# A layer stack in one kernel: new order in the linear attention, expert groups finished three steps behind instead of two, all first expert layers on one side of TensorE

### Which function is being tuned?

```python
x = x + L0_attn(layernorm(x))          # 8 sequences x 512 tokens x 128
x = x + L0_ffn(layernorm(x))           # r = sigmoid(mix_r(x) @ W_r.T); r * (relu(mix_k(x) @ W_k.T)**2 @ W_v.T)
x = x + L1_attn(layernorm(x))          # below
x = x + L1_ffn(layernorm(x))           # below

def L1_attn(x):                        # linear attention, 16 heads of 8, chunks of 128
    h = layernorm(x, ln1_g, ln1_b)
    q, k, v = heads(h @ wq), heads(h @ wk), heads(h @ wv)
    for qc, kc, vc in chunks(q, k, v): # M carries the state from chunk to chunk
        y = M @ qc + (qc @ kc.T * tril) @ vc
        M = M + vc @ kc.T
    x = x + y @ wo
    h = layernorm(x, ln2_g, ln2_b)
    for l in range(3):
        h = gelu(h @ cms_w1[l] + cms_b1[l]) @ cms_w2[l] + cms_b2[l]
    return x + h

def inl(ctrl, x, v):
    a, b, g = split(ctrl, 3)
    v_next = sigmoid(a) * v - softplus(b) * (x - mu)
    return x + 0.1 * sigmoid(g) * v_next, v_next

def L1_ffn(x):                         # 4096 tokens, 8 experts, top 2, expert hidden 64
    top2 experts and weights w = route(x)
    v = 0
    for _ in range(2):                 # "it" = 1, 2
        ctx = [x, v]
        shared = inl(gelu(ctx @ sw1 + sb1) @ sw2 + sb2, x, v)
        routed = sum over the top 2 of w * inl(gelu(ctx @ w1[e] + b1[e]) @ w2[e] + b2[e], x, v)
        x, v = x + halt * (sw*shared + (1-sw)*routed - ...), likewise v
    return x0 + integration_weight * (gelu(x @ rw1 + rb1) @ rw2 + rb2)
```

### What was edited?

In the linear attention's loop TensorE makes the chunk's first product before the product with the carried state, and the three-ahead sequence's products one place earlier; VectorE mixes right behind the first chunk; ScalarE makes the gates before the scaled copy, GpSimd the square before the normed rows. The statistics are aggregated straight into their place, without a copy, outside of the first layer's loop. In the groups, element work, stores, returns and the end of the loop are three steps behind instead of two, the updates start one step later, five buffers hold b and tanh, and eight the slots. The first layer of all four tiles of an expert group is made into PSUM partitions 0 to 63, tile by tile, where before tiles 0 and 2 went to partitions 0 to 63 and tiles 1 and 3 to 64 to 127, in turn. The weights of the second layer are kept once (384 columns for each expert, rows 64 to 127 zero but for the bias) instead of twice.

```diff
@@ -168,11 +168,13 @@
-UPDATE_STEPS = (0, 1, 1, 2, 3, 4, 4, 5, 6, 6, 7, 8, 9, 10, 11, 11)
+UPDATE_STEPS = (0, 1, 1, 2, 3, 4, 4, 5, 6, 6, 7, 8, 9, 10, 10, 10)
 SOFT_TOP = 30.0
 SORT_N = 16
+BEHIND = 3
+HELD_G = BEHIND + 2
 UPDATES = {}
-for _ph, _at in ((0, 16), (1, 30), (2, 45)):
+for _ph, _at in ((0, 17), (1, 31), (2, 46)):
     for _m in range(HT):
@@ -371,11 +373,11 @@
         tx = cut(TEMP, 0)
-        XS = tx(7, TILES, 2 * P)
+        XS = tx(8, TILES, 2 * P)
         W1 = tx(4, TILES, 1 + 2 * EHID)
-        EW2 = tx(EXPERTS * 768)
-        TG = tx(4, TILES, 257)
-        BC = tx(4, TILES, P)
+        EW2 = tx(EXPERTS * 384)
+        TG = tx(HELD_G, TILES, 257)
+        BC = tx(HELD_G, TILES, P)
         AB = [tx(2, SEQ), LX[:, 0:2 * SEQ].rearrange("p (a b) -> p a b", a=2)]
@@ -521,13 +523,13 @@
             is_e = lambda g: 0 <= g < NG and GROUPS[g][0] == "E"
-            for s in range(-1, NG + 2):
+            for s in range(-1, NG + BEHIND):
                 if is_e(s + 5):
...
                         load_in(s + 5)
-                if is_e(s - 2) and by_slots(s - 2):
-                    store(s - 2)
+                if is_e(s - BEHIND) and by_slots(s - BEHIND):
+                    store(s - BEHIND)
                 for f in LATE_STARTS:
@@ -626,12 +628,12 @@
                         .then_inc(S["w_split"], 1)
+                if s is not None:
+                    b_square(s)
                 if t + 2 < NSEQ:
                     hn(t + 2, t % 2)
-                if s is not None:
-                    b_square(s)
-                    if s + 1 < NSEQ:
-                        b_norm(s + 1)
+                if s is not None and s + 1 < NSEQ:
+                    b_norm(s + 1)
@@ -752,9 +752,9 @@
                 gather(2, m)
-            for s in range(last_group(2) + 1, NG + 2):
-                if s - 2 > last_group(2) and GROUPS[s - 2][0] == "E":
-                    slots_back(s - 2)
+            for s in range(last_group(2) + 1, NG + BEHIND):
+                if s - BEHIND > last_group(2) and GROUPS[s - BEHIND][0] == "E":
+                    slots_back(s - BEHIND)
                 for ph, m in UPDATES.get(s, ()):
@@ -762,19 +762,20 @@
-            def all_stats(t, k, src, n, done, total=None):
-                total = done + t + 1 if total is None else total
-                read, done_tiles = S[f"st_a{done // NSEQ}"], S["st_b"]
+            def all_stats(t, k, src, n, done, looped=False):
+                read = S[f"st_a{done // NSEQ}"]
                 for j in range(TILES):
...
                 for j in range(TILES):
-                    last = dve.bn_aggr(mvt[:, k, j], stat[:, k, j])
-                last.then_inc(done_tiles, 1)
-                dve.wait_ge(done_tiles, total)
-                dve.tensor_copy(tiles(MV[:, n], t), mvt[:, k]).then_inc(S["st_c"], 1)
+                    last = dve.bn_aggr(mvt[:, k, j] if looped else MV[:, n, t * TILES + j], stat[:, k, j])
+                if looped:
+                    last.then_inc(S["st_b"], 1)
+                    dve.wait_ge(S["st_b"], t + 1)
+                    last = dve.tensor_copy(tiles(MV[:, n], t), mvt[:, k])
+                last.then_inc(S["st_c"], 1)
@@ -974,11 +975,11 @@
                 chunk(t, k, 0)
+                if s is not None:
+                    b_mix(s)
                 if t + 2 < NSEQ:
...
                 chunk(t, k, 1)
-                if s is not None:
-                    b_mix(s)
                 chunk(t, k, 2)
@@ -1173,23 +1174,23 @@
                 dve.wait_ge(S["p_q"], UNIT_AT[g] + u + 1)
-                dve.tensor_copy(BC[:, g % 4, q_tiles(g, u)], q_part(g, u, 0, P)).then_inc(S["v_b"], 1)
+                dve.tensor_copy(BC[:, g % HELD_G, q_tiles(g, u)], q_part(g, u, 0, P)).then_inc(S["v_b"], 1)
...
                 dve.wait_ge(S["v_b"], UNIT_AT[g + 1])
-                b = BC[:, g % 4].rearrange("p j d -> p (j d)")
+                b = BC[:, g % HELD_G].rearrange("p j d -> p (j d)")
                 dve.tensor_scalar(AB[g // 2 % 2][:, g % 2], b, SOFT_TOP, None, ALU.min).then_inc(S["v_ab"], 1)
...
                 kind, h, it, i = GROUPS[g]
-                e, t, b, uv = EXP_AT[g], HSEQ * h + i, BC[:, g % 4], UV[result_buffer(g)]
+                e, t, b, uv = EXP_AT[g], HSEQ * h + i, BC[:, g % HELD_G], UV[result_buffer(g)]
                 if kind == "E":
-                    y, w = [XS[:, e % 7, :, P * n:P * (n + 1)] for n in (0, 1)]
+                    y, w = [XS[:, e % 8, :, P * n:P * (n + 1)] for n in (0, 1)]
                 elif it == 1:
...
                     y, w = [tiles(YV2, t)[:, :, P * n:P * (n + 1)] for n in (0, 1)]
-                return b, uv[:, :, 0:P], uv[:, :, P:2 * P], y, w, TG[:, g % 4, :, 1:1 + P], TG[:, g % 4, :, 1 + P:1 + 2 * P]
+                return b, uv[:, :, 0:P], uv[:, :, P:2 * P], y, w, TG[:, g % HELD_G, :, 1:1 + P], TG[:, g % HELD_G, :, 1 + P:1 + 2 * P]
@@ -1276,17 +1277,17 @@
-            for s in range(NG + 2):
+            for s in range(NG + BEHIND):
                 if s < NG:
                     copy_b(s, 0)
-                if s >= 2:
-                    elements(s - 2)
+                if s >= BEHIND:
+                    elements(s - BEHIND)
                 if s < NG:
...
                     top_b(s)
-                if s >= 2:
-                    moved_on(s - 2)
+                if s >= BEHIND:
+                    moved_on(s - BEHIND)
                 for what, g in turn_steps(s)[1]:
@@ -1459,10 +1460,10 @@
                     b_copies(s)
+                if s is not None:
+                    b_gates(s)
                 if t + 2 < NSEQ:
                     x1(t + 2)
-                if s is not None:
-                    b_gates(s)
                 if t > 0:
@@ -1546,10 +1547,10 @@
                 act.wait_ge(S["v_b"], UNIT_AT[g] + u + 1)
-                need(act, S["v_el"], g - 3)
+                need(act, S["v_el"], g - HELD_G + 1)
                 a, z = (P, P + 1 + it * P) if kind == "S" else (P, P + it * P)
                 o = 0 if kind == "S" else 1
-                act.activation(TG[:, g % 4, q_tiles(g, u), o:o + z - a], q_part(g, u, a, z), ACT.Tanh, scale=0.5)\
+                act.activation(TG[:, g % HELD_G, q_tiles(g, u), o:o + z - a], q_part(g, u, a, z), ACT.Tanh, scale=0.5)\
                     .then_inc(S["a_t"], 1)
@@ -1561,9 +1562,8 @@
                     for j in range(TILES):
-                        half = slice(EHID * (j % 2), EHID * (j % 2 + 1))
-                        last = act.activation(hT[half, e % 3, P * j:P * (j + 1)], PS[half, bank, P * j:P * (j + 1)],
-                                              ACT.Gelu, bias=W1[half, e % 4, j, 0:1])
+                        last = act.activation(hT[0:EHID, e % 3, P * j:P * (j + 1)], PS[0:EHID, bank, P * j:P * (j + 1)],
+                                              ACT.Gelu, bias=W1[0:EHID, e % 4, j, 0:1])
                 else:
@@ -1860,15 +1860,15 @@
                     project(t + 1, 1 - k)
+                inside(t, k, 0)
                 earlier(t, k)
-                inside(t, k, 0)
                 if s is not None:
...
                 inside(t, k, 2)
-                inside(t, k, 3)
                 if s is not None:
                     b_products(s)
+                inside(t, k, 3)
                 if t > 0:
@@ -2036,7 +2036,7 @@
                         o = q_part(g, u, 0, n)[:, j - tl.start]
-                        last = pe.matmul(o, hT[:, e % 3, P * j:P * (j + 1)], EW2[:, 384 * (j % 2):][:, bass.ds(at[j], n)],
+                        last = pe.matmul(o, hT[:, e % 3, P * j:P * (j + 1)], EW2[:, bass.ds(at[j], n)],
                                          start=True, stop=True)
@@ -2052,12 +2052,11 @@
                     pe.wait_ge(WA[e % 4], 64 * (e // 4 + 1))
-                    for pair in (0, 2):
+                    for j in range(TILES):
+                        part = slice(P * j, P * (j + 1))
                         for a in range(it):
-                            for j in (pair, pair + 1):
-                                part, side = slice(P * j, P * (j + 1)), EHID * (j % 2)
-                                last = pe.matmul(PS[side:side + EHID, bank, part], W1[:, e % 4, j, 1 + EHID * a:1 + EHID * (a + 1)],
-                                                 xTs[:, x % 2, a, part], start=a == 0, stop=a == it - 1)
+                            last = pe.matmul(PS[0:EHID, bank, part], W1[:, e % 4, j, 1 + EHID * a:1 + EHID * (a + 1)],
+                                             xTs[:, x % 2, a, part], start=a == 0, stop=a == it - 1)
                 else:
...
```

More of the change, by code:

```diff
@@ L257, in build @@
         WL = sb("WL", [P, LATE_N])
-        KEEP_N, TEMP_N = 20400, 22600
+        KEEP_N, TEMP_N = 20400, 22300
         with nc.sbuf_tensor("KEEP_R", [P, KEEP_N], F32R) as KEEP_R, nc.sbuf_tensor("TEMP_R", [P, TEMP_N], F32R) as TEMP_R:
@@ L408, in build @@
         swc, hosw, nhosw, asw = so(1), so(1), so(1), so(1)
-        rf = EW2[:, 0:4 * SEQ].rearrange("p (a b) -> p a b", a=2)
```

(37 more changed lines are left out.)

### What did one profiled run look like?

How to read it: one execution, slowest core, us unless ns; L and a number is a source line. 1 busy time by engine, 2 the same in 40 slices (tenths; PEclk the granted TensorE clock), 3 DMA queues, 4 the chain that set the end, 5 groups by cost and what they waited for, 6 DMA issues and landing times. The chain is left out here.

```text
span 1031.8 us, 13381 instructions
## 1 busy us (share of the span) xinstructions
PE 794.2 (77%) x3976; PEld 552.4 (54%) x3976; DVE 687.7 (67%) x1653; ACT 583.6 (57%) x1034; POOL 492.4 (48%) x426
## 2 busy tenths in 40 slices
PE   7799997578888769888999748666675768776678
PEld 4488886344544436766777526444433444443344
DVE  6622334568888867466565589779855889696743
ACT  5744555445544227566766238966754787776622
POOL 1311202445454654314435765537774776567720
PEclk9899999799999979999999777878887899999688
DMA  9930000000000000000001523576656664642123
GB/s 346 425 96 2 0 1 1 1 1 1 0 1 1 1 0 1 1 1 1 1 1 32 179 80 110 189 185 170 212 176 210 187 204 145 203 122 87 51 79 103
DMA packets 75923, 92.92 MB, mean 90 GB/s; under 512 B 24032, under 2 KB 61920, under 8 KB 73808
## 3 DMA queue, kind: packets, MB, share of 16 engines
q1 hardware_dynamic: 65248, 65.87, 20.1%
q0 software_dynamic: 10464, 25.66, 7.9%
q10 hardware_dynamic: 144, 0.59, 0.2%
HBM read 45.95 MB, written 46.13 MB: 89 GB/s over the span
## 5 line engine op out<-in xcount | busy, mean ns | idle before, releaser
L737 POOL DMA_INDIRECT KEEP<-moved,small x96 | 101.8, 1060 | 76.7 <-issue 48.0
L2039 PE MATMUL PS<-TEMP,KEEP 128*128 x320 | 116.0, 505 | 19.3 <-ACT TEMP L1552 18.1
L659 POOL DMA_INDIRECT slots<-KEEP,small x96 | 102.9, 1072 | 46.8 <-issue 28.1
L1552 ACT ACTIVATE TEMP<-PS 128x512 f32<-128x512 f32 (+2 forms) x92 | 51.7, 562 | 111.6 <-DVE TEMP L1176 110.8
L2039 PEld LDWEIGHTS PS<-TEMP,KEEP 128*128 128x128 f32 x320 | 66.6, 223 | 47.0 <-issue 32.5
L2059 PE MATMUL PS<-KEEP,TEMP 128*64 128x128 f32 x480 | 40.3, 309 | 66.1 <-DVE KEEP L1258 35.0
L1913 PE MATMUL PS<-TEMP_R 128*128 128x512 f32 x288 | 78.5, 421 | 15.8 <-POOL TEMP_R L699 9.8
L605 POOL TENSOR_TENSOR KEEP<-KEEP 128x1024 f32<-128x1024 f32 x32 | 63.7, 2007 | 51.2 <-PE PS L1831 49.3
L2059 PEld LDWEIGHTS PS<-KEEP,TEMP 128*64 128x64 f32 x480 | 29.8, 153 | 88.1 <-DVE KEEP L1258 43.3
L1496 ACT ACTIVATE KEEP<-PS,TEMP 128x512 f32<-128x512 f32 x96 | 68.6, 719 | 12.1 <-PE PS L1913 11.7
L1110 DVE TENSOR_TENSOR TEMP_R<-KEEP,TEMP_R 128x512 fp32r<-128x512 f32 x64 | 58.7, 951 | 25.1 <-ACT KEEP L1496 24.9
(11 more groups left out here) (269 smaller groups left out, 1997.7 us busy)
## 6 DMA issues: line engine op xcount, KB each, us to landing
slots<-LX SPq DMA_DIRECT2D x14, 1024.0 KB, 25.4
moved<-LX SPq DMA_DIRECT2D x20, 512.0 KB, 4.0
TEMP<-slots SPq DMA_DIRECT2D x20, 512.0 KB, 4.0
TEMP<-experts SPq DMA_DIRECT2D x80, 64.5 KB
TEMP<-seconds SPq DMA_DIRECT2D x1, 3072.0 KB
TEMP<-early SPq DMA_DIRECT2D x1, 2765.0 KB, 12.0
TEMP<-experts SPq DMA_DIRECT2D x80, 32.5 KB
TEMP<-slots SPq DMA_DIRECT2D x10, 258.0 KB, 3.5
```

The lines of the kernel that those rows point to most:

```text
L659: pool.indirect_dma_start(dst, bass.IndirectOffsetOnAxis(ap=pos[:, h, 2 * m + k:2 * m + k + 1], axis=0), src, None).then_inc(SC[h], 16)
L737: pool.indirect_dma_start(G[:, n % 4, k, 0:w], None, src, bass.IndirectOffsetOnAxis(ap=pos[:, h, 2 * m + k:2 * m + k + 1], axis=0))\
L1552: act.activation(TG[:, g % 4, q_tiles(g, u), o:o + z - a], q_part(g, u, a, z), ACT.Tanh, scale=0.5)\
L2039: last = pe.matmul(o, hT[:, e % 3, P * j:P * (j + 1)], EW2[:, 384 * (j % 2):][:, bass.ds(at[j], n)], start=True, stop=True)
```

### How fast was the old version?

| what | value |
| --- | --- |
| times of 3 runs | 1032.21 us median (1031.83 to 1034.38) |
| profiled execution: its own time, span | 1033.62 us, 1031.8 us |
| granted TensorE clock, mean | 0.913 |
| busy, share of the span | PE 794.2 us (77%), VectorE 687.7 us (67%), ScalarE 583.6 us (57%), GpSimd 492.4 us (48%) |
| 250 to 350 us (linear attention), busy | PE 83.9, VectorE 82.4, ScalarE 45.2, GpSimd 52.0 us |
| 400 to 500 us (three-level block), busy | PE 86.1, VectorE 61.8, ScalarE 63.9, GpSimd 29.3 us |
| 650 to 700 us (groups), busy | PE 32.8, VectorE 39.3, ScalarE 38.4, GpSimd 22.4 us |
| 750 to 800 us (groups), busy | PE 31.4, VectorE 27.0, ScalarE 26.0, GpSimd 30.0 us |
| 800 to 850 us (groups), busy | PE 36.3, VectorE 44.1, ScalarE 39.6, GpSimd 38.7 us |
| 900 to 950 us (groups, last phase), busy | PE 33.5, VectorE 43.8, ScalarE 38.7, GpSimd 34.4 us |

### What did the forecast say?

The prediction took VectorE to set the pace in the expert groups, feeding ScalarE and TensorE. Its terms, 14 + 2 - 4 - 2 + 5 = 15 us gained, gave 1017 us, range 1000 to 1031 us.

### Did it help?

The edit cost 0.59% of the run time.

The changed kernel takes 1039.6 us (median of 10 runs, 1037.37 to 1043.51), the kernel before 1033.85 us beside it (10 runs, 1031.83 to 1036.52): a ratio of 1.0059, 95% interval 1.0041 to 1.0077. It is slower by some 6 us. Two more executions of the changed kernel are on record and not among those ten: one took 1034.93 us, and the profiled one 1044.13 us, more than any of the ten, so its stages are read for their shape and not for their sum.

The account below looks back on a forecast made before the run.

Parts of the forecast that it names:

- The linear attention: Linear attention loop: a copy and semaphore turn leave VectorE, mix and gates come sooner; 5 us gained.
- The groups: Expert groups: 14 us gained from softplus waits, 2 us from stores; 4 us lost in last phase, 2 us on TensorE.
- the softplus step: Expert groups: three steps behind, most of VectorE's wait for ScalarE's softplus goes; estimated 20 to 28 us, 14 us counted.
- The later stores and gathers: Between phases: SyncE's queue gets more time and work, 2 us gained; last phase's GpSimd gathers start a step later, 4 us lost.
- One-sided first layers: Expert groups' first layers: some 30 us more TensorE work, of which only about 2 us reach the path.
- The forecast's way to the slower side: Doubled first layers make ScalarE and VectorE wait in 40 expert groups, late last phase adds a step: 1038 us; slower 0.14.

### Why was the prediction wrong?

The forecast was 15 us faster, 1017 us; the kernel became slower, 1039.6 us against 1033.85 us. Two steps failed. The linear attention was counted as 5 us gained, and its part of the change, alone on the kernel before, costs 2.8 us (ratio 1.0027). The groups were counted as 10 us gained, 14 us of them from waits for the softplus, and they gained nothing: the full change has 1.0059, so by these two ratios they cost some 3.3 us. By size the softplus step is the larger miss; the loss itself is removed by undoing the other.

**The main cause of the loss is the place of the mix in the linear attention, in a step counted as 5 us gained because mix and gates come sooner.** With only the mix put back behind the second chunk and the products behind the fourth chunk's product, the full change fell from a ratio of 1.0059 to 0.9994 (1034.5 us), and on the kernel before with only the linear attention's part from 1.0027 to 0.9987 (1032.79 us). With the products put back and the mix left early the kernel took 1050.98 us (1.0152). The last two kernels differ in the place of the mix only, so with the products at their old place the early mix costs some 17 us, and with the products early as well the same kernel has 1.0027, so the earlier products hide most of it. A kernel with the mix put back and the products left early was not run; what the earlier products gain or cost beside a late mix stays open.

How the mix costs time is read from the traces. In the new order the mix stands on VectorE between the first and the second chunk, whose results free the PSUM that TensorE needs. In the kernel with the mix alone early, the second chunk starts 6.3 us behind the first, where it is 2.8 us with the mix put back. Of these 3.5 us, 1.6 us are a wait beside GpSimd: the mix reads two SBUF tensors, starts some 0.2 us behind a GpSimd product of 1.95 us and lasts 2.33 us, against 0.74 us with it put back. Another 0.6 us VectorE stands idle until ScalarE's scaled copy is there, and the rest is the mix's own work. The Trainium skill, "SBUF — State Buffer", section "SBUF: two separate sides", says that VectorE and GpSimd share a pair of SBUF ports as an exclusive lock when a VectorE operation has two SBUF inputs and the GpSimd operation reads SBUF, so that the later one waits for the whole of the other's instruction. The changed kernel's trace agrees: the mix ends 0.54 us behind the end of the GpSimd product, and the chunk operation, with one of its inputs in PSUM, takes 1.21 to 1.23 us in either kernel. But this wait isn't new in the change. In the kernel before it fell on the scales, 1.55 us for an operation on 128x4 elements that takes 0.16 us in the changed kernel, and the second chunk started 4.1 us behind the first. How the loss divides between the wait beside GpSimd and the mix's place in VectorE's order is thus argued and not shown; no run moved the GpSimd product away with the mix left early. The term should have been a cost, read from what stands behind the mix on VectorE, when its input is there, and whether GpSimd is busy then.

A second sign, TensorE's clock, is not shown to cost time. TensorE was idle for 2.31 us instead of 0.87 us ahead of the projections, in a stretch whose mean granted clock fell from 1.00 to 0.93, that is, at times to 1.2 GHz, and the eight projection records took 4.51 us instead of 3.11 us. With the idle time filled by repeated transposes, on the kernel with the linear attention's part alone, the clock was 0.99 and the records took 3.08 us, but the kernel took 1037.2 us against 1038.0 us, which can't be told apart. With the mix and the products put back in the full change the clock was 0.96, with an idle time of 0.87 us at that place. How much of the loss is the clock stays open.

**The softplus waits, counted as 14 us gained.** They did go: 24.7 us of VectorE's waits in four rows, none after. But VectorE then waited 10.8 us more for gathered rows and 26.1 us more for second-layer products. The first phase shows what was won and lost: from the first copy of b to that of the fourteenth group, the last of the phase, VectorE took 59.4 us (604.9 to 664.3) instead of 63.2 us (603.9 to 667.1), and still GpSimd's first gather came at 688.5 us instead of 684.0 us, as the last group of the phase is finished a step later. The 64 gathers and scatters behind it, between two first gathers, run at about 1.3 us each. The step that failed is that a total of waits was taken for time on the path, and in its place each phase was held by its last group's store. This holds for the late store, which has a run of its own; that the new waits for products come from it as well is not shown.

**The later stores and gathers, counted as 2 us gained and 4 us lost.** The direction of the loss was right and its place too narrow: the first gathers of three phases came 4.4, 10.1 and 15.3 us late in the traces, not only those of the last. With the last two groups of each phase finished in one step, and updates at their old steps, the ratio fell from 1.0059 to 1.0025, 3.5 us. That is the level of the linear attention's part alone (1.0027), so the late store accounts for what the groups lost, within the noise.

**One-sided first layers, counted as 30 us of TensorE work of which 2 us reach the path.** The size of the work was about right: TensorE's busy time rose from 794.2 to 820.0 us, and a block took 1.93 us instead of 1.09 us. With two steps behind they cost some 5.6 us (1043.65 us with them, 1038.0 us without, the linear attention changed in both). With three, putting them on two sides again (the second layer's bias left out) gave 1036.2 us against 1034.5 us in one pair, and 1038.2 us against 1039.6 us in the other: nothing that can be resolved. It looks as if the third step pays mainly for the layers that made room for it; the difference between 5.6 us and nothing is itself hardly clear of the noise.

The forecast's way to the slower side named first layers and the late last phase, at 1038 us. It is close in its time, the late stores were a part of it, and the linear attention was not in it.

What the groups' part of the change is worth comes out differently by pair: 3.3 us lost by 1.0059 and 1.0027, 0.7 us lost by 0.9994 and 0.9987, each with some 2.5 us of uncertainty. The traces speak for a loss: from the first copy of b to the end the changed groups took 437.0 us, and 432.5 us with mix and products put back, while the groups of the kernel before took 427.9 to 431.1 us in five traces. With mix and products put back the change is level with before because its linear attention is then shorter, with the groups starting at 599.8 us instead of 603.9 us, and not because its groups are free.

### What carries over to other kernels?

Before an operation is moved earlier on VectorE, look at what stands behind it there, at whether its input is ready by then, and, where it has two SBUF inputs, at what GpSimd does at that time: here a mix in front of a chunk that frees PSUM cost more than everything else gained. A sum of waits is an upper bound and not a gain; in a pipeline of phases, ask what the last item of a phase delays before deepening the lag, and let the lag catch up there. A part of a change that moves order only deserves its own line in the sum, worked out from a turn of the timeline. And a kernel that is level again after one part is undone may still hold a loss beside a gain: cut the trace where the parts meet.

### What did the runs show of the hardware?

The same mix operation on 128x512 elements took 0.74 us with the mix put back, 1.04 us in the kernel before, where the end of a GpSimd operation of 1.04 us fell into it, and 2.33 us when started 0.16 us behind a GpSimd product of 1.95 us, alike in each of the five turns. The length of such a wait doesn't go by the size of the operation that waits: one on 128x4 elements took 1.55 us when started 0.41 us behind such a product and 0.16 us otherwise. The chunk's product, with one input in PSUM and one in SBUF, was untouched (1.21 to 1.23 us). TensorE's granted clock over 225 to 345 us was 1.00 in the kernel before, 0.93 with 2.3 us of idle time ahead of the projections, 0.99 with that filled down to 1.0 us, but 0.93 in the slowest kernel, where that gap was 0.87 us and another of 3.2 us lay ahead of the last chunk's product: between these two kernels, where in a turn the gap lay made no difference to the mean.
